# Layer 4 of a GNN's edge tail: one product per group of four tiles instead of one per tile

### Which function is being tuned?

```python
h = jnp.maximum(_layernorm(x, axis=-1), 0.0)
# _L0_gnn_ref(h, edge_index, ...):
h = _gin_agg(feature, edge_index)              # x + segment_sum(x[src], dst)
h = jnp.maximum(h @ w1 + b1, 0.0) @ w2 + b2
h = jax.nn.elu(h)
h2 = _gin_agg(h, edge_index)
out = jnp.maximum(h2 @ w3 + b3, 0.0) @ w4 + b4
...
x = x + out
```

### Which lines change?

Layer 4 of the tail is done for four tiles together. The Relu outputs of eight tiles are kept (`f_hi`, `f_lo` now have eight slots, two groups of four). A part of `w4` is the stationary operand and the activations of the group, 512 columns, the moving one, so that the bank `OB` holds the transposed result. One quarter (one `k`, three products) is issued per step. ScalarE copies the bank to `oT`, TensorE transposes it back in four pieces into `HB`, and VectorE adds the residual of all four tiles at once. The residual rows of a group come in one transfer. The scatters stay one per tile, but follow eight steps later, and the loop has eight steps instead of four. VectorE's wait for the node part's last stores moves from ahead of the tail to the first two groups' adds. The last group has two tiles.

```diff
         g_hi = [a1_hi[:, 0, r, :] for r in range(4)]
         g_lo = [a1_lo[:, 0, r, :] for r in range(4)]
         f_z = [z_out[:, 1, r * H:(r + 1) * H] for r in range(4)]
-        f_x = [x_in[:, 0, r * D:(r + 1) * D] for r in range(4)]
         f_pre = [h2[:, q, :] for q in range(2)]
-        f_hi = [h2_hi[:, 0, r, :] for r in range(4)]
-        f_lo = [h2_lo[:, 0, r, :] for r in range(4)]
-        f_out = [x_res[:, 0, r * D:(r + 1) * D] for r in range(4)]
+        f_hi = [h2_hi[:, r // 4, r % 4, :] for r in range(8)]
+        f_lo = [h2_lo[:, r // 4, r % 4, :] for r in range(8)]
+        f_out = [x_res[:, r // 4, (r % 4) * D:(r % 4 + 1) * D] for r in range(8)]
         c_tot = agg_in[:, 0, :]
         w_raw = {1: x_res[:, 0, :], 2: z_out[:, 0, :], 3: z_out[:, 1, :], 4: x_res[:, 1, :]}
 
...
 
             return 4 * (n - r) + 16
 
-        T_FIRST, T_LOOP0 = -3, 12
-        T_LOOP1 = T_LOOP0 + (TE2 - 3 - T_LOOP0) // 4 * 4
-        T_END = TE2 + 9
+        T_FIRST, T_LOOP0 = -3, 24
+        T_LOOP1 = T_LOOP0 + (TE2 - 3 - T_LOOP0) // 8 * 8
+        T_END = TE2 + 17
 
         def quad_loop(engine, body):
 
             for s in range(T_FIRST, T_LOOP0):
-                body(s, s % 4)
-            with engine.Fori(T_LOOP0, T_LOOP1, 4) as s:
-                for r in range(4):
-                    body(s + r, r)
+                body(s, s % 4, s // 4 % 2)
+            with engine.Fori(T_LOOP0, T_LOOP1, 8) as s:
+                for r in range(8):
+                    body(s + r, r % 4, r // 4)
             for s in range(T_LOOP1, T_END):
-                body(s, s % 4)
+                body(s, s % 4, s // 4 % 2)
+
+        def filled8(e):
+
+            return 2 * (e - e % 8) + 16
+
+        def four(e):
+
+            return 4 if not isinstance(e, int) else min(4, TE2 - e)
 
         def own_part(engine, general_case, part, e, q):
 
...
             sp.dma_start(win_rows.rearrange("(t c) -> t c", c=P), nat[0:TE4, 4, :]).then_inc(rows_stored, 16)
             sp.wait_ge(rows_stored, 32)
 
-            def step(s, r):
+            def step(s, r, h):
                 if isinstance(s, int) and s in LATE_OWN["store"]:
                     own_part(sp, general_case, own_store, LATE_OWN["store"][s], LATE_OWN["store"][s] % 2)
                 e, r2 = s + 2, (r + 2) % 4
...
                     wait(sp, t_pre, e - 3)
                     sp.wait_ge(own_stored[r % 2], filled(e, r % 2))
                     sp.dma_start(f_z[r], own_table[bass.ds(e * P, P), 0:H]).then_inc(t_z[r], 16)
-                e, r1 = s - 5, (r + 3) % 4
-                if t_exists(e):
-                    wait(sp, t_out, e - 3)
-                    sp.dma_start(f_x[r1], own_table[bass.ds(e * P, P), H:W]).then_inc(t_x[r1], 16)
+                e, h2 = s - 8, h
+                if r == 0 and t_exists(e):
+                    wait(sp, t_out, e - 4)
+                    sp.dma_start(x_in[:, h2, 0:four(e) * D].rearrange("p (j f) -> p j f", f=D),
+                                 own_table[bass.ds(e * P, four(e) * P), H:W].rearrange("(j p) f -> p j f", p=P))\
+                      .then_inc(t_x[h2], 16)
 
             quad_loop(sp, step)
 
...
                     pool.indirect_dma_start(g_in[r3], None, summed,
                                             bass.IndirectOffsetOnAxis(ap=from_all[:, e:e + 1], axis=0))\
                         .then_inc(t_g[r3], 16)
-                e, r1 = s - 9, (r + 3) % 4
+                e, r1 = s - 17, (r + 3) % 4
                 if t_exists(e):
-                    pool.wait_ge(t_out, e + 1)
+                    pool.wait_ge(t_out, e - r1 + 4)
                     if e == 0:
                         for n in (T - 2, T - 1):
                             pool.wait_ge(out_stored[n % 2], filled(n, n % 2))
                     if chained and e > 0:
-                        pool.wait_ge(t_stored[(r1 + 3) % 4], filled4(e - 1, (r1 + 3) % 4))
+                        pool.wait_ge(t_stored[(e - 1) % 8], filled8(e - 1))
                     pool.indirect_dma_start(out, bass.IndirectOffsetOnAxis(ap=rows[:, e:e + 1], axis=0),
-                                            f_out[r1], None, bounds_check=N - 1, oob_is_err=False)\
-                        .then_inc(t_stored[r1], 16)
+                                            f_out[e % 8], None, bounds_check=N - 1, oob_is_err=False)\
+                        .then_inc(t_stored[e % 8], 16)
 
             with pool.If(general_case > 0):
                 def add(o):
...
             with pool.Else():
                 for s in range(T_FIRST, T_END):
                     step(s, s % 4, z_table, out_all, False)
-            for e in range(TE2 - 4, TE2):
-                pool.wait_ge(t_stored[e % 4], filled4(e, e % 4))
+            for e in range(TE2 - 8, TE2):
+                pool.wait_ge(t_stored[e % 8], filled8(e))
 
         def tail_act(act):
             general_case = is_general(act)
...
 
                 each_tile(act, add)
 
-            def step(s, r):
+            def step(s, r, h):
+                e = s - 14
+                if r == 2 and t_exists(e):
+                    act.wait_ge(t_o_ps, e + 4)
+                    wait(act, t_o_tr, e)
+                    act.activation(oT[:, :], OB[:, :], ACT.Copy).then_inc(t_oT, 4)
                 e, r3 = s - 5, (r + 3) % 4
                 if t_exists(e):
                     act.wait_ge(t_tr_ps, e + 1)
-                    wait(act, t_o_ps, e - 3)
-                    act.activation(f_hi[r3], X[r3][:, :], ACT.Relu).then_inc(t_a_hi, 1)
+                    wait(act, t_o_ps, e - r3 - 4)
+                    slot = 4 * ((h + 1 + (r == 0)) % 2) + r3
+                    act.activation(f_hi[slot], X[r3][:, :], ACT.Relu).then_inc(t_a_hi, 1)
                 e, r1 = s + 1, (r + 1) % 4
                 if t_exists(e):
                     act.wait_ge(t_g[r1], filled4(e, r1))
...
                     for q in range(2):
                         own_add(e + q, q)
                 dve.wait_ge(c_done, CHAIN_END)
-            dve.wait_ge(out_stored[(T - 2) % 2], filled(T - 2, (T - 2) % 2))
-
-            def step(s, r):
+            def step(s, r, h):
                 if isinstance(s, int) and s in LATE_OWN["add"]:
                     own_part(dve, general_case, own_add, LATE_OWN["add"][s], LATE_OWN["add"][s] % 2)
-                e = s - 8
-                if t_exists(e):
-                    dve.wait_ge(t_o_ps, e + 1)
-                    dve.wait_ge(t_x[r], filled4(e, r))
-                    wait(dve, t_stored[r], filled4(e, r) - 16)
-                    dve.tensor_tensor(f_out[r], O[r % 2][:, 0:D], f_x[r], ALU.add).then_inc(t_out, 1)
+                e = s - 16
+                if r == 0 and t_exists(e):
+                    dve.wait_ge(t_o_tr, e + 4)
+                    dve.wait_ge(t_x[h], 2 * (e - 4 * h) + 16)
+                    for slot in range(4 * h, 4 * h + 4):
+                        wait(dve, t_stored[slot], 2 * (e - 4 * h))
+                    if isinstance(e, int) and e in (0, 4):
+                        n = T - 2 + (T + h) % 2
+                        dve.wait_ge(out_stored[n % 2], filled(n, n % 2))
+                    width = four(e) * D
+                    dve.tensor_tensor(x_res[:, h, 0:width], HB[:, 0:width], x_in[:, h, 0:width], ALU.add)\
+                       .then_inc(t_out, 4)
                 e, r2 = s - 6, (r + 2) % 4
                 if t_exists(e):
                     dve.wait_ge(t_a_hi, e + 1)
-                    dve.scalar_tensor_tensor(f_lo[r2], X[r2][:, :], 0.0, f_hi[r2].bitcast(F32), ALU.max, ALU.subtract)\
+                    slot = 4 * ((h + 1 + (r < 2)) % 2) + r2
+                    dve.scalar_tensor_tensor(f_lo[slot], X[r2][:, :], 0.0, f_hi[slot].bitcast(F32), ALU.max, ALU.subtract)\
                        .then_inc(t_a_lo, 1)
                 e, r1 = s - 3, (r + 1) % 4
                 if t_exists(e):
...
 
             quad_loop(dve, step)
 
-        def tail_pe(pe, product):
+        def tail_pe(pe):
             general_case = is_general(pe)
             with pe.If(general_case > 0):
                 def add(o):
...
 
                 each_tile(pe, add)
 
-            def step(s, r):
-                e, r1 = s - 7, (r + 1) % 4
+            def step(s, r, h):
+                e = s - 15
+                if r == 3 and t_exists(e):
+                    pe.wait_ge(t_oT, e + 4)
+                    wait(pe, t_out, e)
+                    for j in range(SUB):
+                        last = pe.transpose(HB[:, j * D:(j + 1) * D], oT[:, j * P:(j + 1) * P], ident[:, :])
+                    last.then_inc(t_o_tr, 4)
+                k = (r + 2) % 4
+                e = s - 10 - k
                 if t_exists(e):
-                    pe.wait_ge(t_a_lo, e + 1)
-                    wait(pe, t_out, e - 1)
-                    product(O[r1 % 2][:, 0:D], lambda a, k: (f_hi, f_lo)[a][r1][:, k * P:(k + 1) * P],
-                            lambda b, k: (w_hi, w_lo)[b][4][:, k * D:(k + 1) * D], KC).then_inc(t_o_ps, 1)
```

(20 more changed lines are left out.)

### Where does the old version spend its time?

How to read it: one execution, slowest core, us unless ns; L and a number is a source line. 1 busy time by engine, 2 the same in 40 slices (tenths; PEclk the granted TensorE clock), 3 DMA queues, 4 the chain that set the end, 5 groups by cost and what they waited for, 6 DMA issues and landing times.

```text
span 3389.2 us, 57981 instructions
## 1 busy us (share of the span) xinstructions
PE 3289.6 (97%) x16279; PEld 2719.3 (80%) x16279; DVE 2082.4 (61%) x4457; ACT 2132.2 (63%) x3827; POOL 1431.6 (42%) x1294
## 2 busy tenths in 40 slices
PE   2999999999999999999999999999999999997998
PEld 2788888888888888888888888888888888885998
DVE  4556666566666666666666666666566665545997
ACT  3666666666666666666666666666666666653443
POOL 4433443344434443344334433443344433323776
PEclk9999999999999999999999999999999999998999
DMA  4222333233332333233323332333233322225896
GB/s 133 64 94 88 103 114 113 92 99 114 113 98 92 114 113 103 89 112 113 107 91 106 114 112 88 103 114 113 92 99 114 104 90 85 95 80 196 266 265 196
DMA packets 196844, 388.78 MB, mean 115 GB/s; under 512 B 26666, under 2 KB 77892, under 8 KB 184222
## 3 DMA queue, kind: packets, MB, share of 16 engines
q1 hardware_dynamic: 154212, 305.93, 26.1%
q0 software_dynamic: 39200, 76.39, 9.6%
q10 hardware_dynamic: 3354, 5.58, 0.5%
HBM read 189.31 MB, written 199.20 MB: 115 GB/s over the span
## 4 chain that ended last, share of the span: by engine, by line
PE 95%; issue 1%; DMA 1%; POOL 1%; DVE 1%; ACT 1%; ACTq 0%; SPq 0%; POOLq 0%; DVEq 0%
PE bank L1263 32%; PE bank L1253 32%; PE bank L1195 12%; PE bank L1280 8%; PE bank L1271 5%; PE bank L537 3%; PE bank L527 1%; PE bank L1288 1%; PE bank L1237 1%; PE bank L1223 0%; DMA agg_table<-e_sum,rep_all 0%; DMA own<-in_x,dst_all 0%; ACTq L804 0%; DMA nat_i<-in_src 0%; PE bank L1222 0%
## 5 line engine op out<-in xcount | busy, mean ns | idle before, releaser
L760 POOL TENSOR_TENSOR h_lo<-h,h_hi 128x512 fp32r<-128x512 f32 x392 | 505.0, 1288 | 1709.5 <-ACT h_hi L888 1709.5
L1112 DVE TENSOR_TENSOR a_lo<-bank,a_hi 128x512 fp32r<-128x512 f32 x392 | 271.2, 692 | 716.6 <-ACT a_hi L874 716.6
L1263 PE MATMUL bank<-w_hi,h_hi 128*128 128x512 f32 x1568 | 652.7, 416 | 0.0
L1263 PE MATMUL bank<-w_lo,h_hi 128*128 128x512 f32 x1568 | 619.7, 395 | 0.0
L1263 PE MATMUL bank<-w_hi,h_lo 128*128 128x512 f32 x1568 | 619.2, 395 | 0.0
L1253 PE MATMUL bank<-a_hi,w_lo 128*128 128x512 f32 x1568 | 617.1, 394 | 0.0
L1253 PE MATMUL bank<-a_hi,w_hi 128*128 128x512 f32 x1568 | 617.0, 393 | 0.0
L1253 PE MATMUL bank<-a_lo,w_hi 128*128 128x512 f32 x1568 | 616.6, 393 | 0.0
L878 ACT ACTIVATE bank<-bank,b_cols 128x512 f32<-128x512 f32 x392 | 257.8, 658 | 300.5 <-PE bank L1253 300.5
L883 ACT ACTIVATE ex<-ex 128x512 f32<-128x512 f32 x392 | 247.7, 632 | 291.4 <-DVE ex L1119 291.4
L1126 DVE SCALAR_TENSOR_TENSOR h<-ex,bank 128x512 f32<-128x512 f32 x392 | 269.9, 688 | 256.3 <-ACT ex L883 256.3
(11 more groups left out here) (159 smaller groups left out, 6130.4 us busy)
## 6 DMA issues: line engine op xcount, KB each, us to landing
z_table<-z_out SPq DMA_DIRECT2D x98, 1024.0 KB, 4.6
own_table<-own SPq DMA_DIRECT2D x98, 320.0 KB, 2.2
x_in<-in_x SPq DMA_DIRECT2D x98, 256.0 KB, 4.6
agg_in<-agg_table SPq DMA_DIRECT2D x98, 256.0 KB, 6.1
x_res<-in_x SPq DMA_DIRECT2D x98, 256.0 KB, 6.7
out<-x_res SPq DMA_DIRECT2D x98, 256.0 KB, 2.0
z_out<-own_table SPq DMA_DIRECT2D x98, 256.0 KB
agg_table<-zeros SPq DMA_DIRECT2D x88, 256.0 KB, 2.3
```

What stands on the lines that cost most here:

```text
L760: pool.tensor_tensor(h2_lo[:, q, c, :], h2[:, c % 2, :], h2_hi[:, q, c, :].bitcast(F32), ALU.subtract)\
L1112: dve.tensor_tensor(a1_lo[:, q, c, :], L1B(n, c)[:, :], a1_hi[:, q, c, :].bitcast(F32), ALU.subtract)\
L1263: last = pe.matmul(Z[j % 2][:, :], H2[a][:, q, k, j * P:(j + 1) * P], W[3][b][:, k * H:(k + 1) * H], start=(k == 0 and m == 0), stop=(k == ...
```

### What were the times without the change?

| | before |
|---|---|
| median of 3 runs | 3394.09 us |
| the profiled execution: its time, its span | 3391.17 us, 3389.2 us |
| busy over the whole span: TensorE, VectorE, ScalarE, GpSimd | 97%, 61%, 63%, 42% |
| 3150 to 3350 us, in the edge tail: DMA | 265 GB/s |
| chain that ended last: TensorE | 95% |
| granted TensorE clock, mean | 0.993 |

### Faster or slower?

About level: a run takes 0.24% more time than it did.

The changed kernel takes 3397.55 us (median of 20 runs, 3391.62 to 3405.36); the kernel before 3388.6 us (median of 20, 3384.45 to 3397.6). The ratio is 1.0024, with a 95% interval of 1.0015 to 1.0033: slower by some 8 to 9 us. The profiled execution after has a span of 3401.3 us, 12.1 us over the 3389.2 us of before; this pair lies further apart than the medians do.

What follows compares the result with a forecast made beforehand. TensorE paced the tail, GpSimd close behind and limiting after the change; 2.3 plus 5.4 us saved, 3 given back, about 4.7 off 3394.09: 3389.5 us, 3381 to 3398 in 8 cases of 10.

Steps and rivals of the forecast that it cites:

- TensorE's saving of some 46 us: Edge tail, layer 4: TensorE falls from 2.68 to 2.2 us a tile, but GpSimd limits the pace to 2.60 to 2.65.
- The eight tiles before the first scatter: Tail after the thirteenth gather, scatters starting eight tiles later: about 2.4 us a tile instead of 2.69, saving 2.3 us.
- The other 77 tiles: Rest of the tail up to the last gather: about 2.62 us a tile instead of 2.69, saving 5.4 us.
- The longer drain: Behind the last gather: 21 scatters at 1.30 us end some 28 us after it, not 25.3, giving back 3 us.
- The rival: Tail: DMA engines at 0.91 cannot take more; pace stays 2.69, drain and latency add 8 us, about 3402; slower 0.14.

### Why was the prediction wrong?

The forecast was 3389.5 us against 3394.09, a small gain of 4.7 us, most likely within 0.2%. The kernel became 0.24% slower (ratio 1.0024, 1.0015 to 1.0033). The main cause: GpSimd's stream of one gather and one scatter per tile was already almost the limit of the tail (2.63 us of a tile's 2.69), so TensorE's relief could not show; and with TensorE relieved, GpSimd's own instructions got longer, by 0.131 us a tile, and its last scatters later. In the profile 7.9 us were lost over the 77 tiles between the 21st and the last gather and 6.0 us behind the last gather, and only 3.6 us gained in the eight tiles before them. That the measured 3397.55 us lies within the forecast's 3381 to 3398 is luck: the kernel before took 3388.6 us in the same comparison, and 1.0024 of the 3394.09 from which the forecast set out is 3402.

- **TensorE's saving of some 46 us would not come through, since GpSimd would take over the pace.** Right. Without the tail's scatters the changed kernel took 3358.13 us in one run (the kernel before beside it 3393.28), and a tile 2.38 us instead of 2.79, with VectorE busy 50.00 of 50 us. In four variants of the changed kernel (the comparisons with two operands, the copy earlier, a shorter operation in place of VectorE's subtraction, and the last two together) a tile is as long as GpSimd's two instructions and 0.611 us of issue, with nothing else in it.
- **The eight tiles before the first scatter would save 2.3 us.** Right in kind: 18.12 us instead of 21.72, 3.6 us saved.
- **The other 77 tiles would go at about 2.62 us and save 5.4.** This step failed. They went at 2.79 us and lost 7.9. The sum took 0.98 and 1.02 us as fixed prices of a gather and a scatter. They depend on what VectorE does when they start: an instruction of GpSimd that starts within the subtraction by which VectorE makes the low part of a gathered tile (two operands in SBUF, 0.68 us) is longer the more of the subtraction is still to come: 1.53 us at its start, 1.17 at 0.4 us, 1.01 at 0.6. In the kernel before, where both engines keep step with TensorE, the subtractions start 2.49 to 2.87 us apart (3150 to 3350 us) and 4 instructions of GpSimd exceed 1.25 us; after the change VectorE works in bursts with halts between, the subtractions start 2.18 to 5.42 us apart, and 21 do. Gather and scatter together grew from 2.016 to 2.147 us a tile: 0.131 x 77 = 10 us, of which 2 come back from shorter waits. Two runs move this term. With the comparisons that follow the subtraction reading two SBUF operands as well, at the same duration, an instruction of GpSimd took up to 1.98 us, a tile took 2.87 us and the kernel 1.0052 of before (1.004 to 1.0064). With a one-operand product of 0.43 us in place of the subtraction, the longest such instruction took 1.27 us, a tile took 2.654 us and the kernel 0.998 (0.997 to 0.9989). That product relieves VectorE too, so its ratio need not be the price of the hold-ups alone; what ties it to them is that a tile was then as long as GpSimd's instructions plus issue, with no wait for VectorE left in it.
- **What made the bursts was not in the forecast at all.** A group's bank is copied by ScalarE, and in its order the copy stands behind the wait for the next gather. TensorE waits up to 4.4 us for it, 26.1 us in 200. With the copy one step earlier the kernel took 3394.18 us, 0.9998 of before (0.9988 to 1.0008), the gathers' mean fell from 1.033 to 0.982 us, and a tile to 2.716. So the order is worth the whole measured loss. How it costs that much is shown in part. Of some 8 us between the two profiles from the 21st gather to the last scatter, 3.2 are shorter gathers and scatters, 2.6 shorter waits of GpSimd and 2.3 the shorter drain; 17 long instructions were left of 21, and the subtractions still came 2.18 to 4.17 us apart. TensorE's halts and the bursts do not by themselves set the pace: with the one-operand product TensorE still waited 23.5 us in 200 for the copy, the products came 1.92 to 4.99 us apart, and a tile took 2.654 us. There the early copy moved the ratio only from 0.998 to 0.9976, inside both intervals. That the bursts cost time by making GpSimd's instructions start early in a subtraction fits all of this; no run moved those starts alone.
- **The longer drain would give back 3 us.** Right in kind, half the size: 31.3 us from the last gather to the end of the last scatter, where 25.3 was measured before and 28 forecast (its own 21 scatters at 0.98 + 0.3 us come to 27). The eight more scatters alone are worth 3.1 us: with nothing but the scatters of the old kernel moved eight steps back it was 28.4 us, and the ratio 1.001 (1.0 to 1.0021). The other 3 us are waits for whole groups, 2.17 and 1.18 us of GpSimd in the trace (0.30 of each is issue), and held-up scatters; the early copy takes 2.3 of them off.
- **The rival, 3402 us through a DMA stream too dense for the engines.** By the ratio its time came nearer than the forecast, but its reason did not occur: the DMA share fell from 0.91 to 0.83, and was 0.89 in the run without scatters, at 2.38 us a tile. The longer drain that it also counted did come (6.0 us of its 8), and scatters did stretch, from 1.043 to 1.114 us, with VectorE and not the DMA engines holding GpSimd.

The Trainium skill states the rule that bears on this, in "SBUF — State Buffer", section "Who interferes with whom": a VectorE instruction with two inputs in SBUF contends with a GpSimd instruction that reads SBUF, as the second input comes through a read interface that both share. By that rule, if a gather or scatter reads SBUF, the subtraction (both inputs in SBUF) should hold it up and the neighbouring operations with one input in PSUM should not; the traces agree, with 1.53 us at the subtraction's start against at most 1.02 in those neighbours in the changed kernel.

Left open: which access of the gather or scatter is held, and why the one-operand product held it too (1.26 us at the product's start). The trace of the changed kernel shows only that a start within the subtraction matters, and that a subtraction which begins later in the instruction does not lengthen it (56 of them: mean 1.00 us, longest 1.02). One instruction elsewhere goes against that: in the run without scatters a gather that started 0.06 us ahead of a subtraction took 1.95 us.

### What carries over to other kernels?

When the engine that bounds a stage is relieved, price the next one from its own queue, issue gaps included, and ask whether its prices hold once the engines no longer keep step: here 0.13 us a tile came from GpSimd instructions that now started early in a VectorE operation with two SBUF inputs. A long instruction that overlaps with two neighbours is blamed on neither before one of them has been changed. When a step is batched, look at what stands ahead of it in the queue of the engine that does it, and count the work that is put behind the last load.

### What did the runs show of the hardware that I had not expected?

- In the steady tail of the changed kernel an indirect DMA's instruction on GpSimd took at most 1.02 us when it started outside VectorE's subtraction and comparisons, up to 1.10 within the comparisons, and up to 1.57 within the subtraction; the subtraction with two two-operand comparisons right behind it made it 1.98 us. A 0.43 us product with one operand in SBUF made it up to 1.27, and up to 1.30 where the copy was early too.
- `tensor_scalar` and `tensor_tensor` took the same time for a 128-column comparison (282 and 283 ns), but a 512-column product with a constant took 430 ns where the subtraction took 683.
- TensorE's granted clock, 1.00 in the tail of the kernel before, was 0.90 to 0.97 in stretches of 50 us of the changed one (3150 to 3350 us). Behind a halt of 4.07 us four products took 1.71 us instead of 0.93; the granted clock there (3238.5 to 3242 us) was 0.56, which is near the lower of its two levels, 1.2 and 2.4 GHz. It is not what set the pace: with the early copy the clock was 0.97 to 1.00, and a tile was still as long as GpSimd's instructions and their issue.
